# The attention exponentials in PSUM instead of SBUF, beside the scores

### What is the reference?

```python
# queries (2048, 128), user_behaviors (2048, 200, 128), masks (2048, 200)
q = broadcast(queries[:, None, :])
feats = concatenate([q, x, q - x, q * x], axis=-1)
h = sigmoid(feats @ w1 + b1)            # 512 -> 80
h = sigmoid(h @ w2 + b2)                # 80 -> 40
scores = h @ w3 + b3                    # 40 -> 1
attn = softmax(where(masks != 0, scores, -2**32 + 1), axis=1)
out = sum(attn * x, axis=1)             # (2048, 128)
```

### What does the change do?

The tile `e` leaves SBUF. It becomes columns 200 to 399 of the PSUM bank that holds the scores in columns 0 to 199. ScalarE writes the exponentials there, and the first two operations of the split read them there. The first scores of the next group wait for the split's second product (`rest_done`) where they waited for the top (`top_done`).

```diff
@@ -159,7 +159,6 @@
         top = sb("top", [128, 1])
-        e = sb("e", [128, L])
         e_sum = sb("e_sum", [128, 1])
@@ -169,7 +168,8 @@
-        z1_ps, z2_ps, wide_ps, score_ps = bank[0:2], bank[2:4], bank[4:7], bank[7]
+        z1_ps, z2_ps, wide_ps, score_ps = bank[0:2], bank[2:4], bank[4:7], bank[7][:, 0:L]
+        e = bank[7][:, L:2 * L]
@@ -440,7 +440,7 @@
                 if half == 0 and g >= 1:
 
-                    pe.wait_ge(top_done, g)
+                    pe.wait_ge(rest_done, g)
```

### What does the profiler show before the change?

One profiled execution on the slowest core, in us unless ns is written; L12 is line 12 of the kernel. 1 busy time (PEld: TensorE's weight loads), 2 busy tenths in 40 slices (PEclk: granted clock), 3 DMA queues, 4 the chain that ended last, 5 costly groups with the idle time before them and its releaser, 6 DMA issues.

```text
span 180.1 us, 9412 instructions; the slowest of 8 cores (177.1 to 180.1 us)
## 1 busy us (share of the span) xinstructions
PE 158.1 (88%) x3880; PEld 123.8 (69%) x3880; DVE 118.4 (66%) x614; ACT 122.4 (68%) x344; POOL 99.5 (55%) x130
## 2 busy tenths in 40 slices
PE   0469987999989999999998979999899999998593
PEld 0358967867776776699967967689767777996120
DVE  5452075685046568946694656856597969789995
ACT  3049788677878787878787775778587978874000
POOL 2949857466675677557666573567477665000000
PEclk9999999999999999999999999999999999999655
DMA  7799998556675676666756473666546561000000
GB/s 136 229 310 287 311 267 226 151 151 174 192 181 178 181 194 182 179 187 177 191 152 169 149 200 91 187 176 184 187 141 188 151 205 61 4 4 4 2 27 5
DMA packets 10266, 28.69 MB, mean 159 GB/s; under 512 B 1264, under 2 KB 1392, under 8 KB 10224
## 3 DMA queue, kind: packets, MB, share of 16 engines
q1 hardware_dynamic: 10224, 28.10, 54.6%
HBM read 27.96 MB, written 0.13 MB: 156 GB/s over the span
## 4 chain that ended last, share of the span: by engine, by line
PE 67%; DVE 21%; issue 5%; DMA 3%; ACT 2%; SPq 0%; ACTq 0%; DVEq 0%
PE bank L412 30%; PE bank L430 21%; PE bank L463 9%; DVE xs L375 8%; PE bank L446 6%; DVE rest L360 4%; DVE part L358 3%; DMA xs<-in_xT 3%; DVE part L363 2%; DVE parts L368 2%; DVE masked L350 2%; ACT e L301 1%; ACT t L292 1%; DVE e_recip L356 1%; DVE bias L322 0%
## 5 line engine op out<-in xcount | busy, mean ns | idle before, releaser
L292 ACT ACTIVATE t<-bank,bias 128x200 f32<-128x200 f32 x256 | 88.7, 429 | 23.8 <-PE bank L412 14.5
L375 DVE SCALAR_TENSOR_TENSOR xs<-xs,bank 128x200 f32<-128x200 f32 x256 | 79.1, 359 | 28.2 <-PE bank L463 27.9
L412 PE MATMUL bank<-xs,wx 128*32 128x200 f32 (+1 forms) x1536 | 85.7, 337 | 10.3 <-DMA xs<-in_xT 6.9
L263 POOL TENSOR_TENSOR wx<-wx_raw,w_xbc 128x320 f32<-128x320 f32 x63 | 55.1, 875 | 50.0 <-PE bank L412 49.5
L412 PEld LDWEIGHTS bank<-xs,wx 128*32 128x32 f32 (+1 forms) x1536 | 55.0, 106 | 21.0 <-issue 13.2
L430 PE MATMUL bank<-t,w_all 128*32 128x200 f32 (+1 forms) x1024 | 62.3, 333 | 2.7 <-issue 2.7
L463 PE MATMUL bank<-parts,user_sel 128*32 128x200 bf16 x1024 | 55.8, 262 | 5.3 <-DVE xs L375 2.7
L463 PEld LDWEIGHTS bank<-parts,user_sel 128*32 128x32 bf16 x1024 | 35.1, 98 | 20.9 <-issue 8.8
L253 POOL TENSOR_TENSOR wx_raw<-early_sb 128x320 f32<-128x320 f32 x63 | 46.8, 743 | 3.3 <-DMA early_sb<-in_early 3.3
L430 PEld LDWEIGHTS bank<-t,w_all 128*32 128x32 f32 (+1 forms) x1024 | 35.9, 100 | 8.1 <-issue 4.0
L280 ACT ACTIVATE t<-bank 128x400 f32<-128x400 f32 x64 | 32.7, 511 | 4.2 <-PE bank L430 3.9
(11 more groups left out here) (25 smaller groups left out, 16.2 us busy)
## 6 DMA issues: line engine op xcount, KB each, us to landing
xs<-in_xT SPq DMA_DIRECT2D x64, 400.0 KB, 3.8
valid_i<-in_masks SPq DMA_DIRECT2D x2, 400.0 KB, 6.1
later_sb<-in_later SPq DMA_DIRECT2D x1, 316.5 KB, 7.5
valid_i<-in_masks SPq DMA_DIRECT2D x1, 300.0 KB, 11.2
early_sb<-in_early SPq DMA_DIRECT2D x1, 288.0 KB, 3.0
out<-pooled_sb SPq DMA_DIRECT2D x1, 120.0 KB, 1.7
out<-pooled_sb SPq DMA_DIRECT2D x1, 8.0 KB, 1.4
```

Of the source, the lines that this page charges most:

```text
L263: nc.gpsimd.tensor_tensor(wx[:, i % WBUF, :, :], wx_raw[:, i % 2, :, :], w_xbc[:, :].rearrange("p (a h) -> p a h", a=1).broadcast_to([128, ...
L292: last = nc.scalar.activation(t1[:, i % 2, j, :], z1_ps[n][:, m * L:(m + 1) * L], ACT.Tanh, bias=bias1[:, j, i:i + 1], scale=0.5)
L375: nc.vector.scalar_tensor_tensor(x_of(u), x_of(u), 1.0, wide_ps[q % WIDE][:, m * L:(m + 1) * L], ALU.mult, ALU.mult, accum_out=pooled_sb[: ...
L412: last = nc.tensor.matmul(z1_ps[n][at:at + units, m * L:(m + 1) * L], wx[:, i % WBUF, j, h:h + units], x_of(i * CHUNK + j), start=True, st ...
```

### How long did it take before?

| | before |
|---|---|
| time, median of 3 runs (range) | 183.04 us (182.72 to 183.91) |
| the profiled execution: time, span of its slowest core | 182.19 us, 180.1 us |
| spans of the eight cores | 177.1 to 180.1 us |
| TensorE matmul busy | 158.1 us (88%) |
| ScalarE busy | 122.4 us (68%) |
| VectorE busy | 118.4 us (66%) |
| GpSimd busy | 99.5 us (55%) |
| chain that ended last, by engine | TensorE 67%, VectorE 21%, issue 5%, DMA 3%, ScalarE 2% |

### What happened to the run time?

Faster: a run takes 1.2% less time than it did.

The kernel went from 182.88 to 180.48 us (medians of four runs each, the three runs of the kernel before that were known at the forecast and a fourth of 181.87 us among them); the ratio is 0.9876 with a 95% interval of 0.9834 to 0.9919. Some executions of any of these kernels fall into a slower state; medians and ratios in this document leave them out, and a ratio is an estimate of its own and need not be the quotient of the two medians beside it. The profiled execution of the changed kernel took 181.93 us, and its slowest core, core 4, has a span of 179.8 us; the eight cores have 175.2 to 179.8 us.

A forecast was written before the change was run, and what follows sets the result against it. TensorE's ordered list bounds the middle: step time plus a 0.53 us stall per group through VectorE. Seven groups at 0.5 us give 3.5 us, less a little, hence 180.0 us, range 178.4 to 182.2 with 8 chances in 10.

The forecast's parts named there:

- The stall on TensorE's path: TensorE's step first needing a group's weights: 2.56 us against 2.03, about 0.53 us stall through VectorE, covered by the saving.
- The size of the two operations: First two operations of VectorE's split: about 0.37 us each with `e` in PSUM, from 0.91 and 0.77, saving 0.94 us.
- What comes back in the third operation: Split's third operation, still reading SBUF: about 0.3 us of the saving may return as a wait, leaving 0.6 or more.
- the forecast's own way to no gain: Collision follows the operation, not `e`, or moves whole into later operations; time stays 183.0 us; within 1% given 0.21.
- The count and the sum: Seven of eleven groups gain: 7 x 0.5 = 3.5 us, less a little where another wait ends just behind.
- The new wait: Next group's scores wait for the second product: free, made within about 4 us, scores come over 8 us later.

### Why was the prediction right, and where its sizes were off?

**The main cause.** While `e` lay in SBUF, the first two operations of the split of the softmax weights were held up by GpSimd's work in SBUF: at the median 909 and 765 ns against 384 and 426 ns with GpSimd idle. In PSUM they take 485 and 426 ns whatever GpSimd does. VectorE hands on a group's weights 0.3 to 0.5 us sooner, and TensorE waits less for them: the operand loads of its widening products stood waiting 31.0 us in the eight cores together before and 9.1 us after, 2.7 us less per core, and a traced step went from 2.80 to 2.32 us. The groups come about 0.3 to 0.5 us closer together, and the kernel went from 182.88 to 180.48 us. Two runs show that it is the collision and not PSUM itself: with GpSimd's work left out after the first chunks, the kernel with `e` in SBUF has groups of four chunks 9.22 us apart in place of 9.65, and with `e` in PSUM 9.20. There the change gains nothing; the kernel took 181.68 us with `e` in PSUM against 180.86 with `e` in SBUF. The Trainium skill, SBUF — State Buffer, section "Who interferes with whom", says that a VectorE instruction with two SBUF inputs contends with a GpSimd instruction that reads SBUF, that one in a 2-port mode contends with GpSimd, and that one with at most one SBUF input outside those modes doesn't; on the last point the trace agrees, with 483 to 489 and 425 to 427 ns in all eleven groups of all cores once `e` was in PSUM. No run here shows which mode an operation ran in.

**The stall on TensorE's path.** The forecast read a step of 2.56 us against 2.03 as a stall of 0.53 us per group through VectorE, and took a split shorter by 0.6 us to cover it whole. The mechanism held; both sizes were off. In the third to seventh group on the eight cores the step took 2.56 to 2.80 us, so that the one read was among the shortest; its median fell from 2.62 to 2.31 us. Of the traced step's stall of 0.77 us 0.48 us went, and the 0.3 us that stay are still the wait for the weights. With the second product of the split in PSUM as well, which shortens the split to 1.82 us, the step's median is 2.03 us and that wait is gone, yet groups of four come no closer than 9.19 us, as with a split of 1.61 us, because a later step then takes 2.4 in place of 2.2 us. The forecast named the wait for the weights alone; in the last small groups the same stall comes through the widening banks that VectorE frees late.

**The size of the two operations.** The forecast took 0.37 us for each with an operand in PSUM, from the pooling operation's 359 ns. That step missed: the first takes 485 ns, 0.10 us more than with `e` in SBUF and GpSimd idle, and the second 426 ns, no less than it had there. The Trainium skill, Perfetto Trace Analysis, section "Optimizing Scalar/DVE Operations", puts VectorE's access overhead at about 60 ns for SBUF and 125 for PSUM in busy time, and the profiled latency at about twice that; the measured difference is 101 ns for the first operation, between the page's 65 and twice that, and none for the second, where the measurement decides.

**What comes back in the third operation.** The forecast allowed 0.3 us. The third operation, which reads SBUF, takes 0.78 us in most groups beside a busy GpSimd where it usually took 0.33, so 0.45 us came back; the split fell by 0.3 to 0.5 us and not by 0.6 or more. This was the forecast's own way to no gain, and it came true in part: the collision moved on to the next operation in SBUF. It took only a part of the change's gain: with the second product in PSUM as well, the third operation took 0.43 us, the split 1.82 us, and the kernel 179.67 us beside 180.69, with ratios to the kernel before whose intervals overlap.

**The count and the sum.** The forecast was 7 x 0.5 = 3.5 us, less a little for another wait, which gave 180.0 us. Eight intervals between groups shortened: five by 0.3 to 0.5 us and three by about 0.4 us, less 0.1 us in the tail where the slower PSUM operand stands alone, an estimate of 2.6 to 3.6 us; measured were 2.4 us. Two terms were mis-sized so that the gain came out smaller, the PSUM operand (0.49 and 0.43 us in place of 0.37) and what came back (0.45 us in place of 0.3); two errors went the other way, a stall that was larger than the one read and one interval more. That they made up for each other in part, and the time stayed within the range, is partly luck.

**The new wait.** The forecast called it free. With the wait alone the kernel took 184.21 us beside 184.60, ratio 0.9977 with an interval across 1.

### What carries over to other kernels?

When an operation on VectorE takes two lengths in one trace, set its ends beside GpSimd's on the timeline: if the long ones end just behind an operation of GpSimd, suspect that the two collide over SBUF, and run the kernel once with GpSimd idle to see whether the long ones go. Here an operand in a bank of PSUM that had room took the wait away. Look then at the next operation in SBUF, which inherited part of it here, and at how much of the time saved the path asks for: here 0.3 to 0.5 us of each group, and another 0.3 us taken off the same step brought groups at most 0.1 us closer. A row without idle time is no proof that a wait is gone: compare the start of the waiting operation with the end of what it waits for, and look at the operand loads (PEld) too.

### What did the runs show that was not expected?

- The operation that multiplies by two scalars and writes bf16 takes 384 ns from SBUF and 485 ns from PSUM, at GpSimd idle in both; the one with two tensor inputs takes 426 ns from either. The exponentials, written to PSUM, take 432 ns on ScalarE against 462 to SBUF.
- Before, the collision fell in most groups on one of two patterns, 0.2 us apart in sum: 1.07 and 0.77 us for the first two operations and 0.33 for the third, or 0.38, 0.92 and 0.66. In the second the first operation escapes the wait and the next ones have it.
- TensorE stands still, in every kernel, for up to 2.8 us at a time in the midst of a list of products without the profile naming a release (the "issue" of the waits): between 30 and 165 us 13.0 us in the eight cores together before, 20.7 in the changed kernel, 21.6 when it ran again, 17.0 with the new wait alone, and 15.9 to 26.0 in the other runs. Single groups come up to 2.8 us later than the smallest interval. The pauses stand at fixed places: all 241 of at least 0.2 us in the eight traces lie, to within one row, a multiple of 256 rows apart in TensorE's list, with its operand loads, matmuls and waits counted. The queue that the profile calls "instruction" moves 31 packets of 16 KB in an execution, about one for each 256 of TensorE's 8030 rows, and the pauses end 1.0 to 2.5 us, 1.4 at the median, after the end of such a packet. So TensorE most likely waits there for the next part of its own instructions, which no run tested; whether the change adds to these pauses stays open.
